# Steps 32 to 34 of a transformer and mixture-of-experts kernel written out by hand, with the last routing groups regrouped

## What was changed

The loop now ends with its 32nd turn, and each engine has a function drain() after it, in which the remaining work of rows 6 and 7 is listed by hand. In it row 7's output layer is accumulated in four PSUM banks that the attention has left (LAST_BANKS), one group of products behind each GELU, and row 7's last two norms are done on VectorE. The norms of rows 3, 5 and 6 are partly done by ScalarE instead of VectorE (F_BY_ACT, G_BY_ACT). The routing groups are now (0, 3), (3, 5), (5, 8): rows 3 and 4 together, and rows 5, 6 and 7 together, with one count for each group. The turns, logits and choices of rows 3 to 7 all stand in the tail. Fewer scatters stand in the loop and three portions in the drain. In the routing some small VectorE operations are merged or left out (the highest probability is no longer sought, since the shifted logits make it one). The diff, cut to its core:

```diff
-        LOOP_COUNTS = {(28, 0): (0,), (28, 1): (1,)}
-        LOOP_SCATTERS = {(28, 3): 2, (29, 1): 2, (29, 3): 2, (30, 1): 2, (30, 3): 2, (31, 1): 2, (31, 3): 2, (32, 1): 4, (32, 2): 2, (33, 1): 4}
+        LOOP_SCATTERS = {(28, 3): 2, (29, 1): 2, (29, 3): 2, (30, 1): 2, (30, 3): 2, (31, 1): 2, (31, 3): 2}
+        COUNTS_AT = (28, 0)
         LOOP_ROWS = 3
-        NORM_ROWS = 4
-        ROUTES = ((0, 3), (3, 4), (4, 6), (6, 7), (7, 8))
-        COUNTS = ((0, 2), (2, 3), (3, 4), (4, 6), (6, 7), (7, 8))
-        LOOP_PARTS = 2
+        LAST_BANKS = (0, 1, 4, 6)
+        F_BY_ACT, G_BY_ACT = (0, 1, 2, 3, 5, 6), (0, 1, 2, 5, 6)
+        ROUTES = ((0, 3), (3, 5), (5, 8))
...
-            for k in range(STEPS + 3):
+            for k in range(STEPS):
...
             late = 2 * LOOP_ROWS * NT
-            scatter_row(late, late + 2 * NT)
+            pool_f_root(pool, 7)
+            scatter_row(late, late + 3)
             pool_g_root(pool, 6)
-            pool_f_root(pool, 7)
-            scatter_row(late + 2 * NT, late + 2 * NT + 3)
+            scatter_row(late + 3, late + 5)
             pool_g_root(pool, 7)
-            scatter_row(late + 2 * NT + 3, 2 * TILES)
+            scatter_row(late + 5, 2 * TILES)
...
+            pe.wait_ge(gelu_done, TILES * L)
+            pe_turn(pe, 3, ps[:, 3, :])
+            pe_logits(pe, 3)
+            pe_turn(pe, 4, ps[:, 3, :])
+            pe_logits(pe, 4)
+            pe.wait_ge(y2_done, TILES * L)
+            pe_counts(pe, 1)
+            pe_turn(pe, 5, ps[:, 3, :])
+            pe_logits(pe, 5)
             pe_turn(pe, 6, ps[:, 3, :])
             pe_logits(pe, 6)
-            pe_counts(pe, 3)
-            pe.wait_ge(y2_done, TILES * L)
             shared(0)
-            pe_counts(pe, 4)
             pe_turn(pe, 7, ps[:, 3, :])
             pe_logits(pe, 7)
             shared(1)
             shared_down(0)
-            pe_counts(pe, 5)
+            pe_counts(pe, 2)
             for r in range(2, B):
...
+            f_mult(dve, 5)
+            f_add(dve, 5)
+            dve_g_statistics(dve, 5)
+            dve_f_statistics(dve, 6)
+            dve_logits_shift(dve, 3, 5)
+            dve_route_choose(dve, 1, 0)
             dve_f_statistics(dve, 7)
+            dve_route_choose(dve, 1, 1)
+            dve_route_weights(dve, 1)
+            g_mult(dve, 5)
+            dve_route_pick(dve, 1)
+            dve_route_place(dve, 1)
+            g_add(dve, 5)
+            f_mult(dve, 6)
             dve_f_centre(dve, 7)
-            dve_logits_shift(dve, 6, 7)
+            f_add(dve, 6)
             dve_f_finish(dve, 7)
+            dve_g_statistics(dve, 6)
             dve_g_statistics(dve, 7)
+            g_mult(dve, 6)
             dve_g_centre(dve, 7)
-            dve_route_choose(dve, 3, 0)
+            g_add(dve, 6)
             dve_g_finish(dve, 7)
-            dve_route_choose(dve, 3, 1)
-            dve_route_weights(dve, 3)
-            dve_route_pick(dve, 3, 4)
-            dve_route_place(dve, 3)
             shared_hidden(0)
-            dve_logits_shift(dve, 7, 8)
+            dve_logits_shift(dve, 5, 8)
+            dve_route_choose(dve, 2, 0)
             shared_hidden(1)
-            dve_route_choose(dve, 4, 0)
-            dve_route_choose(dve, 4, 1)
-            dve_route_weights(dve, 4)
-            dve_route_pick(dve, 4, 5)
-            dve_route_place(dve, 4)
+            dve_route_choose(dve, 2, 1)
+            dve_route_weights(dve, 2)
+            dve_route_pick(dve, 2)
+            dve_route_place(dve, 2)
...
+            def drain():
+                last, tiles = STEPS - 1, TILES * L
+                layer, at = LAYER[last], ORDER[last] * NT
+                scatter_next(3)
+                wait(pool, mv1_done, tiles - 2)
+                pool.tensor_scalar(var1[:, 0:2], mv1[:, 0:2, 1], LN_EPS, None, ALU.add).then_inc(var1_ready, 2)
+                pool.tensor_scalar(less_mean1[:, 0:2], mv1[:, 0:2, 0], -1.0, None, ALU.mult).then_inc(less_mean1_ready, 2)
+                wait(pool, var1_ready, tiles - 2)
+                wait(pool, norm1_done, tiles - 6)
+                pool.tensor_tensor(rstd1[:, 0:2], var1[:, 0:2], halfneg[:, 0:2], ALU.pow).then_inc(rstd1_ready, 2)
+                wait(pool, rstd1_ready, tiles - 2)
+                wait(pool, less_mean1_ready, tiles - 2)
+                pool.tensor_tensor(shift1[:, 0:2], less_mean1[:, 0:2], rstd1[:, 0:2], ALU.mult).then_inc(shift1_ready, 2)
+                f_add(pool, 3)
+                wait(pool, norm1_done, tiles - 2)
+                pool.tensor_tensor(xg1[:, :, :], xn1[:, 0:2, :], gains[:, 0, layer:layer + 1, :].to_broadcast([P, 2, D]), ALU.mult
+                                   ).then_inc(xg1_done, 2)
+                wait(pool, xg1_done, tiles - 2)
+                pool.tensor_tensor(X[:, at:at + 2, :], xg1[:, :, :], gains[:, 1, layer:layer + 1, :].to_broadcast([P, 2, D]), ALU.add
+                                   ).then_inc(x1_ready, 2)
+                scatter_next(2)
+                root2(last - 2, mv2, var2[:, :], rstd2[:, :])
+                shift_2(last - 2, mv2)
+                wait(pool, mv1_done, tiles)
+                pool.tensor_scalar(var1[:, 2:4], mv1[:, 2:4, 1], LN_EPS, None, ALU.add).then_inc(var1_ready, 2)
+                wait(pool, var1_ready, tiles)
+                pool.tensor_tensor(rstd1[:, 2:4], var1[:, 2:4], halfneg[:, 0:2], ALU.pow).then_inc(rstd1_ready, 2)
+                scale_2(last - 2)
+                pool_g_root(pool, 3)
+                root2(last - 1, last_mean_var, var2[:, :], rstd2[:, :])
+                shift_2(last - 1, last_mean_var)
+                pool_f_root(pool, 4)
+                root2(last, z_mean_var, z_small[:, 0, :], z_small[:, 2, :])
+                pool_g_root(pool, 4)
+                scale_2(last - 1)
+                scatter_next(2 * LOOP_ROWS * NT - scattered[0])
+                pool_f_root(pool, 5)
+                pool_g_root(pool, 5)
+                pool_f_root(pool, 6)
+
...
+            def drain():
...
+                def x1_turned(step_no, bank):
+                    wait(pe, x1_ready, (step_no + 1) * NT)
+                    for n in range(NT):
+                        mm = pe.transpose(ps[:, bank, n * P:(n + 1) * P], X[:, ORDER[step_no] * NT + n, :], ident[:, :])
+                    mm.then_inc(x1t_ps, 4)
+
+                def last_in(step_no, j):
+                    pe.matmul(ps[:, 3 if j % 2 else 5, :], w1[:, LAYER[step_no], j * P:(j + 1) * P], x1T[:, :], start=True, stop=True
+                              ).then_inc(h_ps, 1)
+
+                wait(pe, v_sb, tiles)
+                wait(pe, qk_ready, tiles)
+                x1_turned(last - 1, 3)
+                attend(tiles - 2, 2, (att_t_sb, tiles - 3))
+                att_transpose(tiles - 3)
+                ffn_out(after, 0, tiles - 3)
+                project(after, tiles - 3, 1)
+                wait(pe, x1t_sb, tiles - 4)
+                wait(pe, gelu_done, tiles - 8)
+                last_in(last - 1, 0)
+                attend(tiles - 1, 3, (att_t_sb, tiles - 2))
+                last_in(last - 1, 1)
+                att_transpose(tiles - 2)
+                ffn_out(after, 1, tiles - 2)
+                project(after, tiles - 2, 1)
+                wait(pe, gelu_done, tiles - 7)
+                last_in(last - 1, 2)
+                wait(pe, gelu_done, tiles - 6)
+                last_in(last - 1, 3)
+
+                wait(pe, att_ready, tiles)
+                wait(pe, att_t_sb, tiles - 1)
+                pe.transpose(ps_t[:, 0:P], att[:, :], ident[:, :]).then_inc(att_t_ps, 1)
+                project(after, tiles - 1, 1)
+
+                wait(pe, gelu_done, tiles - 4)
+                wait(pe, y1_done, tiles)
+                wait(pe, y2_done, tiles - 8)
+                for n in range(NT):
+                    for j in range(FC):
+                        mm = pe.matmul(ps[:, 7, n * P:(n + 1) * P], hT[:, j, n * P:(n + 1) * P], w2[:, LAYER[last - 1], j, :],
+                                       start=(j == 0), stop=(j == FC - 1))
+                    mm.then_inc(w2_ps, 1)
+
+                wait(pe, att_t_sb, tiles)
+                x1_turned(last, 6)
+                wait(pe, x1t_sb, tiles)
+                last_in(last, 0)
+                last_in(last, 1)
+                wait(pe, p_done, tiles)
+                for j in range(FC):
+                    wait(pe, gelu_done, tiles - 4 + j + 1)
+                    if j + 2 < FC:
+                        last_in(last, j + 2)
+                    for n, bank in enumerate(LAST_BANKS):
+                        mm = pe.matmul(ps[:, bank, 0:D], hT[:, j, n * P:(n + 1) * P], w2[:, LAYER[last], j, :],
+                                       start=(j == 0), stop=(j == FC - 1))
+                        if j == FC - 1:
+                            mm.then_inc(w2_ps, 1)
+
...
+            def drain():
+                last, tiles, after = STEPS - 1, TILES * L, STEPS * NT
```

(144 more changed lines are left out.)

303 lines of the change are left out of this document (141 added, 162 removed).

## What the kernel has to compute

```python
h = _layernorm(x) * (1 + ca) + sa
for l in range(4):
    q, k, v = h @ Wq[l] + bq[l], h @ Wk[l] + bk[l], h @ Wv[l] + bv[l]
    att = causal_linear_attention(elu(q) + 1, elu(k) + 1, v)   # chunks of 128
    h = _ln(h + att @ Wo[l] + bo[l], g1[l], be1[l])
    h = _ln(h + gelu(h @ W1[l] + b1[l]) @ W2[l] + b2[l], g2[l], be2[l])
x = x + ga * _ln(h, gf, bef)                     # norm "f"
h = _layernorm(x) * (1 + cb) + sb                # norm "g"
vals, idx = top_k(softmax(h @ router_w + router_b), 2)
pos = cumsum(one_hot(idx))                       # place of a token at its expert, in token order
expert_inputs[idx, pos] += h                     # only where pos < capacity
y = silu(expert_inputs @ w_gate) * (expert_inputs @ w_up) @ w_down
x = x + gb * (h + mlp(h, shared weights) + sum_k vals * y[idx, pos])
```

## The kernel as it stood

| | |
|---|---|
| median of 3 runs | 1130.89 us (1130.69 to 1134.49) |
| the profiled execution | 1131.91 us, its span 1130.2 us |
| busy, share of the span | PE 83%, DVE 75%, POOL 68%, ACT 50% |
| PE in tenths, 40 slices | 1678999999999999999899998899965348899970 |
| granted clock in tenths, 40 slices | 9988999999999999999999999999998568999995 |

### Profiler output for the unedited kernel

The page is one execution under the profiler, slowest core; times in us unless marked ns, Lnnn a source line. Parts: engine busy times, 40 slices in busy tenths (PEclk is TensorE's granted clock), DMA queues, the critical chain, the costliest instruction groups (busy, mean ns, idle before and its releaser), DMA issues. The chain is left out here.

```text
span 1130.2 us, 18742 instructions
## 1 busy us (share of the span) xinstructions
PE 939.0 (83%) x4851; PEld 669.3 (59%) x4851; DVE 847.3 (75%) x2445; ACT 567.3 (50%) x1412; POOL 769.8 (68%) x980
## 2 busy tenths in 40 slices
PE   1678999999999999999899998899965348899970
PEld 0345766666666676766666666666644325677650
DVE  2688888888888888888888878888877563166445
ACT  2335666665666656667676555566643113233320
POOL 3477777677776777777888666588876457057770
PEclk9988999999999999999999999999998568999995
DMA  9993000000000000000000000000000001044438
GB/s 238 260 223 23 1 1 1 2 1 1 2 1 1 1 2 1 1 1 1 1 1 1 1 1 1 1 11 10 11 20 10 12 27 55 27 119 137 136 93 230
DMA packets 67345, 47.16 MB, mean 42 GB/s; under 512 B 22386, under 2 KB 58658, under 8 KB 67114
## 3 DMA queue, kind: packets, MB, share of 16 engines
q1 hardware_dynamic: 52792, 32.77, 12.4%
q0 software_dynamic: 4608, 9.51, 2.5%
q10 hardware_dynamic: 9842, 3.69, 1.4%
HBM read 24.71 MB, written 21.23 MB: 41 GB/s over the span
## 5 line engine op out<-in xcount | busy, mean ns | idle before, releaser
L1199 POOL TENSOR_TENSOR kv<-qk,v 128x1024 f32<-128x1024 f32 x128 | 252.6, 1974 | 4.7 <-DVE qk L1627 4.4
L1313 PE MATMUL ps<-kv,tri 128*128 128x384 f32 (+1 forms) x768 | 247.2, 459 | 0.0
L1633 DVE TENSOR_TENSOR prod<-ps,qk 128x1152 f32<-128x1152 f32 x128 | 173.1, 1352 | 52.8 <-PE ps L1313 52.8
L1313 PEld LDWEIGHTS ps<-kv,tri 128*128 128x128 f32 x768 | 139.2, 195 | 70.3 <-issue 4.6
L1641 DVE TENSOR_REDUCE red<-prod 128x144 f32<-128x1152 f32 x128 | 173.2, 1353 | 4.4
L1362 PE MATMUL ps<-x1T,w 128*128 128x512 f32 x256 | 134.8, 608 | 7.7 <-ACT hT L1496 4.2
L1351 PE MATMUL ps<-w,hT 128*128 128x128 f32 x1024 | 133.0, 286 | 5.1 <-issue 3.6
L1351 PEld LDWEIGHTS ps<-w,hT 128*128 128x128 f32 x1024 | 126.9, 202 | 17.0 <-issue 17.0
L842 POOL DMA_INDIRECT expert_out_scratch<-kv,dest_u x80 | 77.9, 974 | 66.0 <-DVE kv L1030 44.6
L1467 ACT ACTIVATE rl<-ps 128x256 f32<-128x256 f32 x128 | 48.7, 380 | 130.4 <-PE ps L1301 130.1
L1301 PE MATMUL ps<-wqkv,xT 128*128 128x384 f32 x256 | 108.1, 505 | 0.0
(11 more groups left out here) (225 smaller groups left out, 2135.1 us busy)
## 6 DMA issues: line engine op xcount, KB each, us to landing
kv<-expert_in_scratch SPq DMA_DIRECT2D x16, 330.0 KB, 3.0
expert_in_scratch<-room SPq DMA_DIRECT2D x16, 325.0 KB, 11.7
expert_out_scratch<-room SPq DMA_DIRECT2D x4, 1024.0 KB, 10.7
mod<-mod_scratch SPq DMA_DIRECT2D x1, 2304.0 KB, 9.0
x_wide<-in_L_attn_x_dram SPq DMA_DIRECT2D x8, 256.0 KB, 6.4
ewg<-in_L_ffn_w_gate_dram SPq DMA_DIRECT2D x16, 88.0 KB
expert_out_scratch<-kv,dest_u POOLq DMA_INDIRECT x80
w<-in_L_attn_W_dram SPq DMA_DIRECT2D x1, 1024.0 KB, 9.9
```

The costliest lines, as they stand in the source:

```text
L1199: pool.tensor_tensor(kv[:, n, 0:HD * D].rearrange("p (e h d) -> p e h d", e=HD, h=H), qk[:, n, 1, :].rearrange("p (h d) -> p h d", h=H).un ...
L1313: mm = pe.matmul(ps_cum[:, j, 0:columns], tri[:, :], kv[:, n, j * CB:j * CB + columns], start=True, stop=True)
L1633: dve.tensor_tensor(prod[:, :].rearrange("p (b e c) -> p b e c", b=3, e=3), ps_cum.rearrange("p b (e c) -> p b e c", e=3), qk[:, n, 0, :]. ...
```

## On the chip

The edit saved 3.2% of the run time.

The changed kernel takes 1096.41 us (median of 4 runs, 1092.27 to 1098.53) where the kernel before takes 1130.79 us: a ratio of 0.9684, with a 95% interval of 0.9647 to 0.9722, so about 34 us less. The profiled execution took 1094.94 us, with a span of 1093.1 us, 37.1 us under the span before.

What follows compares the result with a forecast made beforehand. It took a chain from row 7's last layer over its norms and routing to the shared expert as the bound: 28 us earlier, 3 given back, 1130.9 - 25 = 1106 us, 8 times in 10 between 1092 and 1120.

Steps and rivals of the forecast that it cites:

- this chain: From row 7's last layer over its norms and routing to the shared expert: bounds the kernel where the change acts, 25 us gained.
- That step: Row 7's last layer: left at about 868 us instead of 896.3, 28 us earlier.
- Its reason: Row 7's hidden layer no longer stands behind the norms, turns and logits of rows 3 to 5; 28 us earlier.
- what the tail gives back: From row 7's output to the third shared row: 51 us instead of 48, that row starting at about 919.
- The scatters of the merged group: Rows 5 to 7, placed at about 923 us: 24 scatters end at 953, with load 957, level with TensorE.
- the forecast's rival: VectorE's longer tail list delays placement to 953 or later: about 1135 us; chance of slower by over 0.5%: 0.05.
- The experts were not untouched: The 16 experts and the sum, from 983 us on, were forecast as untouched by the change.

## Review

### Why the prediction was right in its direction and range, and where it was wrong

The forecast was 1106 us (1092 to 1120), faster with a chance of 0.9; it was measured at 1096.41.

**The main cause.** The gain comes from row 7's last layer: it is through at 852.78 us instead of 896.30. Of these 43.5 us, 32.6 were won in the hand-written drain and 10.9 in the loop before it; 11.1 were given back in the tail, between row 7's output and the third row of the shared expert. One experiment put an old wait back, the turn (the transpose ahead of the router) of row 3 in front of row 7's hidden layer. Counted from the end of the loop, row 7's output came 5.55 us later and the first expert 3.75, and the kernel went to 0.9723 (0.9701 to 0.9745) of the time before, from 0.9684 (0.9647 to 0.9722), some 4.4 us. It works through the lists: row 5's and row 6's norms, for which the tail then waits, stand behind row 7's output in VectorE's list, as row 6's root stood behind it in POOL's list before the change. The forecast named this chain and put row 7 28 us earlier. That step held: the drain alone gave 32.6. But the 28 was an estimate without a sum of waits behind it, so that it came near is in part luck.

**Its reason was too narrow.** The forecast had row 7's hidden layer stand behind the norms, turns and logits of rows 3 to 5. Only 14.2 us were won there, from the layer's input to the hidden layer (15.8 us before, 1.6 after); another 17.1 were won from the hidden layer to the end of the output layer (24.6 before, 7.5 after), which the forecast did not name. And TensorE's list was not the only one that held row 7 back. In the kernel before, with only the turns, logits and routing of rows 3 to 5 moved behind row 7 (and POOL's roots ahead of its scatters), row 7's output came 7.0 us earlier and the time fell by 1.8 us, within the spread of the runs, since TensorE then stood 6.38 us for VectorE's residual of row 6, and VectorE 7.14 us for POOL's root. The change sets a new order on all three engines and gives the last output layers free banks; how the 31.3 us divide between order and banks was not tried, and neither was the move of the norms of rows 5 and 6 to ScalarE undone alone.

**A term was left out: the loop.** The forecast counted nothing for the turns of rows 0 to 2 inside the loop, though the diff moves them to another bank. Step 31 starts 10.9 us earlier. With only those turns put back, steps 24 to 26 took 80.49 us instead of 74.36, the experts began 6.4 us later in a trace whose loop ended 9.1 us later, and the time was 1100.7 us (a ratio of 0.9704, with an interval that overlaps that of the change). Step 27, where the shorter choice of experts runs, gave 2.4 us in every trace of a changed kernel; that the shorter choice is the cause was not tried. The other 2 us lie in steps with the same code or do not recur: 1.1 by step 5, and 0.8 in step 28, which takes 28.8 us in the four other traces of changed kernels, 28.0 before and 27.2 in this one.

**A term was mis-sized: what the tail gives back.** Forecast 3 us, from 48 to 51 between row 7's output and the third shared row; measured 11.1, to 59.1. The forecast did name the five scatters of POOL ahead of row 5's root, 6.3 us, and the norms that rows 5 and 6 keep for after row 7, but took 3 us for both without saying why. With those scatters moved behind the roots, VectorE's idle time fell from 10.72 to 4.05 us, the third shared row came 6.3 us earlier, counted from the end of the loop, and the kernel took 1088.46 us. What makes up the other 4.8 us of the 11.1 was not tried. In the trace of the change row 5's statistics end at 853.98 and its root starts at 861.95, right behind the last of the five. The Trainium skill, page "PSUM — Partial Sum Buffer", section "Engine vs sequencer instructions", says that the queues of ScalarE, VectorE and GpSimd are strict FIFO (first in, first out); the trace agrees with it here: the root, with its statistics ready, starts 8.0 us later, behind what POOL's list has ahead of it, 6.2 us of it the five scatters.

**The scatters of the merged group.** The forecast had rows 5 to 7 placed at about 923 us and the scatters end level with TensorE's shared expert, at 953, with 957 for the landing of the load (its own terms, 923, 30 and 3.0, make 956). They end at 944.71, and with 3.0 us for the load the data are there about 5 us before TensorE's first transpose at 952.51. With row 7 routed apart they ended at 936.17 and the time was 1095.37 us, the same. The three rows were placed at 914.4 us, far from the 953 at which the forecast's rival, a slower kernel by VectorE's longer list, would have begun.

**The experts were not untouched.** From the first transpose to the end it is 3.9 us less, from the same code. TensorE's waits for the experts' rows (us in total, times, longest), before and then after:

```profile
PE ps L892 <- DMA kv<-expert_in_scratch: 4.9, 6, 1.2
```

```profile
PE ps L877 <- DMA kv<-expert_in_scratch: 1.0, 4, 0.3
```

That is the 3.9 us. Both kernels made from the one before show it too (6.4 us with POOL's roots put ahead of its scatters, 5.8 with the turns moved as well), and the changed one with a part altered does not (0.4 to 1.2). What makes these loads land later in the old drain was not tried and stays open.

The errors partly cancel: by the traces, against the forecast, the loop gave 10.9 us more, the drain 4.6 more, the shared expert and the experts 4.8 more, and the tail 8 less. That the sum lies only 10 us off is therefore luck as well as judgement.

### What to carry to other kernels

When a pipelined loop drains, its order is that of the steady state, and the last item's few operations stand behind other work in every engine's list; moving them ahead on TensorE alone uncovered here a wait for VectorE and brought row 7 out 7.0 us earlier, where the order set on all engines, with free banks, brought 32.6. Count each piece of a large diff where it runs: a bank moved in the loop was worth 6.1 us there, about a fifth of what the drain won. And look at what a long run of DMA issues stands in front of: with five scatters moved from ahead of one root the whole kernel took 8 us less.

### What was not expected of the hardware

TensorE, left waiting in the tail, was granted 0.50 of its clock from 860 to 890 us, where it was busy for 5.7 of 30 us, and the first products of the shared expert took 2.05 us a pair where later ones take 1.02. Ahead of the third shared row it waited again, for 3.82 us, until the count at 910.51. Behind this wait it was granted 0.50 again, from 910 to 914 us, and that row's first pair took 1.97 us. With the five scatters moved the wait was 3.82 us too, the granted clock stayed at 1.00, and the pair took 1.05. So 2.0 of the 8.3 us by which the experts then came earlier hang on the clock behind a wait of equal length.

The same loop code also takes different times: from the start of step 28 to that of step 29 the change took 27.2 us, and 28.8 in the four other traces of changed kernels, where that step is the same. Differences of 1 to 2 us between single traces are not read as effects here.
